# Attention steps with all four transposed score tiles first

**Profile.** How to read it: one execution, slowest core, us unless ns; L and a number is a source line. 1 busy time by engine, 2 the same in 40 slices (tenths; PEclk the granted TensorE clock), 3 DMA queues, 4 the chain that set the end, 5 groups by cost and what they waited for, 6 DMA issues and landing times.

```text
span 1112.6 us, 16596 instructions
## 1 busy us (share of the span) xinstructions
PE 1033.1 (93%) x5840; PEld 514.1 (46%) x5840; DVE 864.3 (78%) x1652; ACT 657.5 (59%) x1227; POOL 287.3 (26%) x283
## 2 busy tenths in 40 slices
PE   5899999999899999999899999999899999997792
PEld 5653444433344454454344455455343345554682
DVE  6587978888879888888899887676788996613567
ACT  3105776677756767667667767555666775564231
POOL 4200235950233322000433412100430020104225
PEclk9956999999979999999899999999889999999897
DMA  7842123121411331112312422120212110005006
GB/s 255 178 103 30 48 82 119 37 67 36 110 30 57 98 116 37 46 61 63 78 30 87 128 62 56 30 63 17 73 29 69 30 30 2 29 12 218 0 1 207
DMA packets 58147, 78.57 MB, mean 71 GB/s; under 512 B 20816, under 2 KB 39120, under 8 KB 57040
## 3 DMA queue, kind: packets, MB, share of 16 engines
q1 hardware_dynamic: 57872, 77.11, 24.0%
q10 hardware_dynamic: 192, 0.39, 0.2%
HBM read 44.97 MB, written 27.26 MB: 65 GB/s over the span
## 4 chain that ended last, share of the span: by engine, by line
PE 71%; DVE 22%; issue 2%; DMA 2%; POOL 1%; ACT 1%; POOLq 0%; ACTq 0%; SPq 0%; DVEq 0%
PE acc L473 19%; PE scoresT L454 15%; PE scores L431 13%; DVE max_half L781 13%; PE scoresT L487 5%; PE scoresT L489 4%; PE scoresT L488 4%; PE scoresT L497 2%; PE scoresT L506 2%; PE scoresT L499 2%; PE scoresT L498 2%; PE scores L487 1%; PE scoresT L533 1%; PE scores L489 1%; PE scores L488 1%
## 5 line engine op out<-in xcount | busy, mean ns | idle before, releaser
L781 DVE TENSOR_REDUCE max_half<-scores 128x1 f32<-128x512 f32 x1024 | 643.4, 682 | 147.7 <-PE scores L431 146.7
L671 ACT ACTIVATE probs<-scoresT 128x512 f32<-128x512 f32 x1024 | 549.1, 598 | 224.5 <-PE scoresT L454 224.2
L431 PE MATMUL scores<-stack 48*128 48x512 f32 x1024 | 296.7, 441 | 32.9 <-DVE max_half L781 29.2
L473 PE MATMUL acc<-probs,v_now 128*32 128x512 f32 x2048 | 283.3, 626 | 0.4 <-ACT probs L671 0.4
L454 PE MATMUL scoresT<-stack 51*128 51x512 f32 x1024 | 269.6, 499 | 0.2 <-ACT probs L671 0.2
L454 PEld LDWEIGHTS scoresT<-stack 51*128 51x128 f32 x1024 | 104.5, 189 | 268.7 <-ACT probs L671 213.6
L431 PEld LDWEIGHTS scores<-stack 48*128 48x128 f32 x1024 | 146.9, 195 | 109.5 <-DVE max_half L781 100.6
L473 PEld LDWEIGHTS acc<-probs,v_now 128*32 128x32 f32 x2048 | 41.0, 109 | 78.6 <-issue 51.0
L487 PE MATMUL scoresT<-f_hi,w_hi 128*128 128x512 f32 x138 | 61.5, 445 | 6.0 <-issue 3.3
L1117 POOL TENSOR_SCALAR f_hi<-whole 128x512 fp32r<-128x512 f32 x36 | 22.6, 629 | 171.0 <-ACT whole L701 120.3
L1210 POOL TENSOR_SCALAR cell<-cell_sum 128x1024 f32<-128x1024 f32 x8 | 8.4, 1047 | 199.5 <-DVE cell_sum L871 199.5
(11 more groups left out here) (168 smaller groups left out, 1024.7 us busy)
## 6 DMA issues: line engine op xcount, KB each, us to landing
stack<-halves SPq DMA_DIRECT2D x378, 64.0 KB, 2.8
halves<-parts SPq DMA_DIRECT2D x32, 512.0 KB, 3.1
x<-in_x SPq DMA_DIRECT2D x4, 1024.0 KB, 7.4
xn<-in_x SPq DMA_DIRECT2D x3, 1024.0 KB, 5.8
x_spill<-x SPq DMA_DIRECT2D x3, 1024.0 KB, 4.6
pre_spill<-attn SPq DMA_DIRECT2D x12, 256.0 KB, 2.0
stack<-pre_spill SPq DMA_DIRECT2D x3, 1024.0 KB, 7.1
probs<-x_spill SPq DMA_DIRECT2D x12, 256.0 KB, 6.4
```

Of the source, the lines that this page charges most:

```text
L431: mm(scores[m % BANKS][:, :], q_of(slot, h)[0:STACK, kt * P:(kt + 1) * P], k_of(slot, h)[0:STACK, kh * HALF:(kh + 1) * HALF], start=True, ...
L473: one = mm(acc[j:j + 32, :], v_now[:, kt, head * VW:head * VW + 32], probs[:, step % (LAG + 1), h, qh * HALF:(qh + 1) * HALF], start=(kt = ...
L671: run(probs[:, step % (LAG + 1), h, qh * HALF:(qh + 1) * HALF], scoresT[ph.turn(m)[0]], ACT.Exp).then_inc(exp_done, 1)
L781: v.tensor_reduce(max_half[:, hp % 2, col:col + 1], scores[m % BANKS][:, :], AX.X, ALU.max).then_inc(scores_used, 1)
```

**Old kernel.**

| what | value |
|---|---|
| time, median of 3 runs | 1124.05 us (1108.5 to 1132.28) |
| profiled execution: time, span | 1114.42 us, 1112.6 us |
| mean granted TensorE clock | 0.95 |
| busy: TensorE | 1033.1 us (93%) |
| busy: VectorE | 864.3 us (78%) |
| busy: ScalarE | 657.5 us (59%) |
| busy: GpSimd | 287.3 us (26%) |
| chain that ended last | TensorE 71%, VectorE 22%, issue 2%, DMA 2% |

**Reference program.**

```python
# x: (4, 1024, 256), 16 heads of 16 columns
h = layernorm(x) * (1 + ca) + sa
q, k, v = (h @ W.T + b for each of the three)          # split into heads
probs = softmax(q @ k.T / 4)                           # 1024 x 1024 for each head
out = (probs * col_scale) @ v                          # column 0 is halved
x = x + ga * (out @ Wo.T + bo)
h = layernorm(x) * (1 + cb) + sb
# a gated recurrence over the four batches, 256 wide
c = sigmoid(h_t @ wf.T + c @ uf.T + bf) * c + sigmoid(h_t @ wi.T + c @ ui.T + bi) * tanh(h_t @ wc.T + c @ uc.T + bc)
x = x + gb * tanh(h @ wo.T + c_final @ uo.T + bo)
```

**Patch.** In a step TensorE issues all four transposed score tiles, then score tiles 0 and 1, the value products, score tiles 2 and 3, and the filling. Before, transposed score tiles 2 and 3 came behind the value products. On ScalarE the copy of the value products' accumulator, once in eight steps, comes behind all four exponentials in place of between the second and the third.

```diff
                 for i in range(STEPS):
-                    for n in (0, 1):
+                    for n in range(4):
                         exponents(ph, i, n)
                     if maxima_run(ph, i):
                         for n in (0, 1):
                             max_scores(ph, i, n)
                     if prior or i >= LAG:
                         weigh_values(ph, i)
-                    for n in (2, 3):
-                        exponents(ph, i, n)
                     if maxima_run(ph, i):
                         for n in (2, 3):
                             max_scores(ph, i, n)
...
-            def exponentials(ph, i, tiles):
+            def exponentials(ph, i):
                 step = STEPS * ph.b + i
                 wait_past(act, pv_done, step - LAG)
-                for n in tiles:
-                    h, qh = T_ORDER[n]
+                for n, (h, qh) in enumerate(T_ORDER):
...
-                    exponentials(ph, i, (0, 1))
+                    exponentials(ph, i)
                     if i % KT == LAG - 1 and (prior or i >= KT):
                         evacuate_output(ph, i // KT)
-                    exponentials(ph, i, (2, 3))
                     if i in ph.at:
                         evacuate(ph, *ph.at[i])
```

**Outcome.** Change in run time: +6.3%.

| | before | after |
|---|---|---|
| time, median | 1116.64 us (1108.5 to 1132.28) | 1183.96 us (1179.11 to 1186.56) |
| ratio | | 1.0635, 95% interval 1.058 to 1.069 |
| profiled execution: time, span | 1114.42 us, 1112.6 us | 1179.11 us, 1177.2 us |
| mean granted TensorE clock | 0.950 | 0.967 |

The change makes the kernel 6.35% slower. Some executions of one kernel fall in a slower state at a lower granted clock, and each ratio in this document compares the fast ones alone. In the profiled runs the granted clock is a little higher after than before, so the clock is not what costs the time: between the first step and the last, TensorE had its lower clock of 1.2 GHz for 61 us before and for 27 us after.

A forecast was written before the change was run, and what follows sets the result against it. It took a step to be bound by TensorE, with VectorE close behind. Projection steps 48 us plus transpose steps 24 us, less 8 us, on 1124 us gave 1188 us, range 1150 to 1225 us.

The forecast's parts named there:

- The main cause: Ring of four scoresT banks: the next step's fourth exponent tile must wait for the read of the bank just filled.
- The stall in a projection step: TensorE's stream, first run of four tiles: fourth issued near 383.2, waits until about 383.8, a new stall of 0.5 us.
- The sum by kinds of steps: 96 projection steps lose 48 us, about 95 transpose steps 24 us; 72 us less 8 us gives 64 us.
- the term for the transposes: Transpose steps: VectorE's fuller queue and score-tile load waits absorb part, so 0.25 us each, 24 us.
- What was absorbed: Projection steps where VectorE is late anyway: 8 us taken off the sum of 72 us.
- The other side: VectorE sets most steps, stalls replace waits for maxima, ScalarE's waits go; time about 1120 us; within 2% given 12%.

The follow-up runs named there:

- the first four experiments: Changed kernel with fourth tile put back, 1130.12 us; with transposed tiles 2, 3 late, 1114.05; evacuations cut in kernel before, 1129.4, and in changed one, 1185.64.

**Why the prediction was right.**

**The time.** The prediction said 1188 us, range 1150 to 1225 us, slower by over 2% with 85%. Measured were 1183.96 us against 1116.64 us. The main cause is the one it gave: the fourth transposed tile of a step uses the PSUM bank that the step before has just filled with a projection or a transpose, and with all four tiles first it comes before that bank has been read. With that order undone for tiles 2 and 3, and the score tiles left as close together as in the changed kernel, the kernel took 1114.05 us, 1.0034 of the time before (0.9983 to 1.0084). In the changed kernel's trace the fourth tile's load starts 0.05 us after ScalarE's evacuation ends (401.32 and 401.27 us), and it did the same where the evacuation was cut to a quarter of its columns and where the filling was moved. With the fourth tile alone put back, about 0.4 of the 0.6 us that a step loses came back. And with ScalarE's evacuations of q/k projections cut, all 24 steps behind them fell by the 0.3 us of the cut, while the 30 behind projections whose evacuation was left as it was stayed as they were.

That the number came so close is in part luck. The prediction added 64 us to 1124 us; measured were 67.3 us on 1116.64. The steps lost 76.8 us where the clock was full in both profiled runs, and the kernel before had the lower clock for 34 us longer within its steps, which took some of it back.

**The stall in a projection step.** The prediction took 0.5 us, from an evacuation that ends at 383.72 us and a fourth tile that could be issued at 383.2 and would start at about 383.8. (These two instants are 0.6 us apart, so the 0.5 was rounded down.) Measured: the step takes 4.52 us in place of 3.91, 0.61 us more. The fourth tile starts 0.51 us later than the third one, which is the predicted wait. The other 0.1 us was not in the sum. Tiles start two at a time, and in the kernel before all eight do; here the third transposed tile and the second score tile start alone, because the fourth tile, once it is let go, starts with the first score tile. With the evacuation cut from 0.69 to 0.37 us, the step fell from 4.52 to 4.21 us in the changed kernel and stayed at 3.91 us in the kernel before.

**The sum by kinds of steps.** The prediction had 48 us for 96 projection steps, 24 us for 95 transposes, and took off 8 us. It called nearly every step one with a filling; 61 of 256 have none. By the filling of the step before, and over the first 241 steps, 87 steps behind projections lost 45.2 us (32.9 + 12.3), and 95 behind transposes lost 30.7 us (29.8 + 9.5 - 8.6). Over all steps at the full clock projections cost 44.4 us and transposes 40.2 us: the term for the transposes was the one sized too small. Within the transposes 0.25 us for each was a mean of unlike things. The step behind a transpose of the attention output lost 1.0 us (4.16 to 5.14), since VectorE reads it in three instructions that stand behind two maxima. The step behind the small transpose of the maxima lost nothing (4.36 to 4.10).

**What was absorbed.** The prediction took off 8 us for projection steps where VectorE is late. Of the 96 steps behind a projection, 72 lost about 0.61 us, four lost 0.4 us, twelve, whose projection VectorE reads, lost nothing, and eight, in which no score tiles are left to issue, got a little shorter. More was given back in steps without a filling ahead (198.2 to 185.6 us over 59 steps). Part of that is the clock and not the change: the steps that had the full clock in both runs give back 7.8 us. It goes with fewer waits of score tiles for a maximum (12.7 us in place of 29.2): VectorE catches up while TensorE stands still. That this is the whole of it isn't shown.

The clock hides some of the loss elsewhere too. In the profiled run before, the granted clock was at its lower level of 1.2 GHz for 13.7 us while three steps with feature transposes went through in 5.38, 5.21 and 4.52 us; the median of such steps is 3.26 us.

**The other side.** The prediction's rival was that VectorE sets most steps and hides the stalls, at 1120 us. It does so in some: the steps with a projection for ScalarE behind the transpose of the maxima take 4.54 us before and after, by the median. There are only eleven of them. VectorE's idle time before its maxima rose from 147.7 to 204.1 us: it was made to wait, and didn't hide the stalls.

**An alternative that fell, and where it came back.** That VectorE starves because its score tiles come close together would have made the kernel with that spacing alone slow, and it took the time of before. With all four transposed tiles first and the filling moved ahead of the last two score tiles, the kernel took 1158.57 us (1.0416 of before) and not the 1120 to 1150 us that the explanation of the wait alone gave. There the wait for the filled bank was shorter, but a score tile waited for the ring of three score banks (its load at 389.43 us, released by a maximum), and the transpose of the maxima, now issued earlier, waited 11.1 us for VectorE's numbers.

**What stays open.** With the fourth tile alone put back the kernel took 1130.12 us, 1.0155 of before (1.009 to 1.022), and a q/k step 4.14 us. That five tiles in a run cost 0.21 us more than four is measured; that a tile without a partner is the reason is read from the starts of the matmuls. What makes two tiles partners isn't known: in most pairs they are of different heads, but in this kernel two of head 0 start together, and no run with another order of heads was made. How much of the time above 1120 to 1150 us each of the two new waits in the kernel with the filling moved costs wasn't separated either. Nor was a fifth bank for the fillings tried: the eight banks are all in use.

**What to carry to other kernels.**

When tiles are moved forward in an engine's order, list for each which user had its buffer last, and how long after that one's end its read is over; a ring of four is no cushion if the fourth place is the filling right ahead. The distance that matters is in time between the last write of the old user and the first of the new one, and work that stood between them for another reason (here 1.66 us of value products and score tiles) may be what hid the read. To test such a wait, put the order back for the one suspected tile, or change the length of the read, and look at the length of the step: totals can hide it when the same edit moves another engine.

**What the runs showed of the hardware.**

VectorE's scaling of 128 x 256 from SBUF to SBUF takes 0.40 us alone, and ends 0.15 us after a GpSimd instruction that it met: 0.77 us beside one of 0.62 us, 1.44 us beside one of 1.27 us. A cast of 128 x 16 takes 0.17 us alone; 12 that met a GpSimd instruction in the kernel with the filling moved took 1.05 to 1.25 us, and each ended 0.03 us after that instruction. A maximum read from PSUM keeps its time beside such a GpSimd instruction (0.67 us at 352.78 in the kernel before, with GpSimd's 1.27 us from 352.80), and so does one read from SBUF: in the kernel before, four of the 32 reductions of 128 x 32 met a GpSimd instruction and took 0.17 us like the rest. The Trainium skill's page "SBUF — State Buffer", section "Who interferes with whom", states that VectorE and GpSimd share a port pair under an exclusive lock, that `tensor_scalar` can take it and that `tensor_reduce` on trn2 never contends; the trace agrees on the last two, with the numbers above. The lock itself isn't seen, but scalings and casts that end just behind GpSimd's end fit it.

Matmuls over 48 or 51 rows, of which one head's lie in one half of the array and the other's in the other half, start together in pairs, 0.00 us apart, and the next pair 0.22 to 0.34 us later; a run of four tiles takes 0.67 us and one of five 0.88 us. The Trainium skill's page "TensorE: Matmul & The Clock Gate", section "The mechanism", says that tiles with different row groups overlap while matmuls stay in program order; the trace agrees: tiles of the two heads start together, and the tile that waited kept the score tiles behind it waiting too. In the kernel with the fourth tile put back two tiles of one head start together as well (396.83 us), so the runs don't show that different rows are what it takes.

The time of one kernel moves with the granted clock. In the thirteen runs of the kernel before beside the first four experiments, the fastest had a mean granted clock of 0.965 and took 1101.33 us, the slowest 0.936 and 1124.31 us.
